# Pool normalises six batches, six projection buffers, and a reordered passage to the experts

**Profile.** How to read it: one execution, slowest core, us unless ns; L and a number is a source line. 1 busy time by engine, 2 the same in 40 slices (tenths; PEclk the granted TensorE clock), 3 DMA queues, 4 the chain that set the end, 5 groups by cost and what they waited for, 6 DMA issues and landing times.

```text
span 636.6 us, 18902 instructions
## 1 busy us (share of the span) xinstructions
PE 560.8 (88%) x6699; PEld 310.8 (49%) x6699; DVE 500.0 (79%) x1126; ACT 437.4 (69%) x771; POOL 329.4 (52%) x566
## 2 busy tenths in 40 slices
PE   2657899999999999999999999998879799899970
PEld 2321243343443343343343343342379799799970
DVE  4868899989789789789879879879737467766687
ACT  2552488878778788878878878878735555467761
POOL 4444111134456666666666667667137646755670
PEclk9887999999999999999999999999979899999995
DMA  7873300120120220220230130001123223232645
GB/s 206 310 221 115 103 29 6 44 64 12 40 63 18 63 69 17 61 71 15 54 80 15 48 86 16 26 20 32 40 63 84 59 60 86 80 90 64 197 133 169
DMA packets 51916, 48.24 MB, mean 76 GB/s; under 512 B 18688, under 2 KB 46384, under 8 KB 51104
## 3 DMA queue, kind: packets, MB, share of 16 engines
q1 hardware_dynamic: 44304, 36.27, 21.4%
q0 software_dynamic: 4320, 8.92, 4.3%
q10 hardware_dynamic: 3200, 1.84, 1.0%
HBM read 28.77 MB, written 16.53 MB: 71 GB/s over the span
## 4 chain that ended last, share of the span: by engine, by line
PE 64%; DVE 19%; ACT 6%; issue 4%; DMA 3%; POOL 2%; SPq 0%; DVEq 0%; POOLq 0%; ACTq 0%
PE ps L1049 15%; PE ps L1008 13%; PE ps L1039 11%; DVE neg_max L1353 10%; PE ps L1117 8%; PE ps L1128 8%; ACT P L1215 3%; ACT diag L1225 2%; PE ps L1076 1%; DMA Q<-y_rows 1%; PE ps L1091 1%; PE ps L1108 1%; DMA k_parts<-parts 1%; PE ps L1027 1%; DVE ln_stats L257 1%
## 5 line engine op out<-in xcount | busy, mean ns | idle before, releaser
L1353 DVE TENSOR_REDUCE neg_max<-ps 128x1 f32<-128x512 f32 x512 | 321.4, 684 | 55.3 <-PE ps L1008 53.1
L1215 ACT ACTIVATE P<-ps,zero 128x1024 f32<-128x1024 f32 x256 | 272.2, 1112 | 71.3 <-PE ps L1039 71.1
L1008 PE MATMUL ps<-K,Q 128*32 128x512 bf16 x2048 | 184.5, 384 | 5.2 <-DVE neg_max L1353 4.8
L1039 PE MATMUL ps<-Q,K 128*32 128x512 bf16 x2048 | 155.2, 379 | 7.7 <-ACT P L1215 5.9
L1049 PE MATMUL ps<-P,V 128*32 128x512 f32 x1024 | 133.2, 594 | 0.5 <-ACT P L1215 0.5
L1559 POOL DMA_INDIRECT y_rows<-P,to_now x71 | 74.3, 1047 | 72.0 <-DVE P L1405 35.2
L1008 PEld LDWEIGHTS ps<-K,Q 128*32 128x32 bf16 x2048 | 54.4, 95 | 110.2 <-DVE neg_max L1353 60.4
L1271 ACT ACTIVATE parts<-ps,parts 128x128 f32<-128x128 f32 x228 | 65.0, 373 | 40.5 <-PE ps L1117 40.5
L1039 PEld LDWEIGHTS ps<-Q,K 128*32 128x32 bf16 x2048 | 51.7, 96 | 77.9 <-issue 26.8
L771 POOL DMA_INDIRECT h_sorted<-diag,slot x64 | 65.0, 1015 | 28.0 <-POOL max_parts L79 12.5
L1117 PE MATMUL ps<-parts 128*128 128x128 f32 x456 | 62.6, 282 | 2.0 <-DVE parts L1386 1.5
(11 more groups left out here) (231 smaller groups left out, 600.5 us busy)
## 6 DMA issues: line engine op xcount, KB each, us to landing
Q<-q_parts SPq DMA_DIRECT2D x24, 384.0 KB
xs<-h_sorted SPq DMA_DIRECT2D x71, 65.0 KB
W<-w_t SPq DMA_DIRECT2D x2, 2048.0 KB, 10.9
q_parts<-parts SPq DMA_DIRECT2D x8, 384.0 KB, 3.2
Q<-y_rows SPq DMA_DIRECT2D x6, 512.0 KB, 4.2
diag<-att_u SPq DMA_DIRECT2D x128, 16.0 KB
Q<-max_parts SPq DMA_DIRECT2D x96, 4.0 KB, 1.7
out<-Q SPq DMA_DIRECT2D x6, 256.0 KB, 2.5
```

Source lines behind the costliest of these rows:

```text
L1008: ins = eng.matmul(ring_bank(*unit)[QUAD * q:QUAD * (q + 1), :], Q[buffer_of(g)][:, g % NG * G + j, at:at + QUAD], K[buffer_of(g)][:, 0, : ...
L1039: ins = eng.matmul(bank(2 * u + j)[QUAD * q:QUAD * (q + 1), :], K[p][:, 1, at:at + QUAD], Q[p][:, g % NG * G + 2 * u + j, :], start=True, ...
L1215: nc.scalar.activation(P[s % 2][:, 2 * u:2 * u + 2, :], bank(2 * u, 2).rearrange("p (j t) -> p j t", j=2), ACT.Exp, bias=zero[:], scale=SC ...
L1353: eng.tensor_reduce(neg_max[g % 2][:, j * T + s:j * T + s + 1], ring_bank("maximum", g, s, j), AX.X, ALU.max, negate=True).then_inc(ring_u ...
```

**Starting point.**

- time, median of 3 (lowest to highest): 638.59 us (637.37 to 639.97)
- the profiled execution: its own time, its span: 638.35 us, 636.6 us
- TensorE (PE) busy: 560.8 us, 88% of the span
- VectorE (DVE) busy: 500.0 us, 79%
- ScalarE (ACT) busy: 437.4 us, 69%
- GpSimd (POOL) busy: 329.4 us, 52%

**Reference program.**

```python
mod = (_silu(L0_c) @ L0_wmod).reshape(L0_c.shape[0], 6, 1, -1)
sa, ca, ga, sb, cb, gb = ...
h = _layernorm(x, axis=-1) * (1 + ca) + sa
x = x + ga * _L0_attn_ref(h, L0_attn_Wq, L0_attn_Wk, L0_attn_Wv)
h = _layernorm(x, axis=-1) * (1 + cb) + sb
x = x + gb * _L0_ffn_ref(h, L0_ffn_router_w, L0_ffn_w1, L0_ffn_b1, L0_ffn_w2, L0_ffn_b2)
# attention: softmax(q k^T / sqrt(8)) v, per head
# ffn: logits -> top 2 of 8 -> softmax of the two -> gelu(h w1 + b1) w2 + b2, mixed by weight
```

**Change tried.**

1. Projections: six sets of buffers in the place of four (the sets lie tighter in one tensor).
2. Loop: the normalisation of batches 0 to 5, four activations on ScalarE before, becomes four operations on Pool, right behind the root. Pool makes the rows ahead of the batch's route 1, and its route 2 moves a group later, beside route 3.
3. Passage: on VectorE batch 6's rows go ahead of the last operations of the first tile list; on TensorE its transposes and logits go some steps later, and its ranks and slots in among the first tiles; the queue makes the shift of the last group ahead of a regroup, and the last two regroups earlier in the tile loads.
4. Experts: batch 7's sums and heads come one tile later; its root is ahead of scatter 11; its normalisation goes from ScalarE to VectorE; batch 6's routes go from tiles 1, 3, 5, 7 to 2, 5, 14, 17.

```diff
-        SETS = 4
-        parts = [sb(f"parts{n}", [D, 2, 3, S], BF16) for n in range(SETS)]
+        SETS, SET = 6, 3 * (S + 128)
+        all_parts = sb("parts", [D, SETS * SET], BF16)
...
-        TURN_LATE, LOGITS_LATE = (GROUPS - 1, 0, 3), (GROUPS - 1, 1, 3)
+        TURN_LATE, LOGITS_LATE = (GROUPS - 1, 1, 1), (GROUPS - 1, 2, 3)
...
+        def normalized(eng, b):
+            eng.wait_ge(rstd2_own, START + (b + 1) * NEWTON_OPS)
+            if b >= 2:
+                eng.wait_ge(rows_own, START + (b - 1) * ROWS_OPS)
+            for n in range(b * T, (b + 1) * T):
+                eng.tensor_scalar(xn2[b % 2][:, n - b * T, :], X[:, n, :], rstd2[:, n:n + 1], shift2[:, n:n + 1],
+                                  ALU.mult, ALU.add).then_inc(xn2_done, 1)
...
+        ROUTE_SEVENTH_AT = {2: 0, 5: 1, 14: 2, 17: 3}
@@ on sync @@
-                    if g > 0 and g + 1 < GROUPS:
+                    if 0 < g < GROUPS - 2:
                         regroup(g - 1)
                     if g + 1 < GROUPS:
                         shift(g + 1)
+                    if g == GROUPS - 2:
+                        regroup(g - 1)
...
+                regroup(GROUPS - 2)
                 for t in range(NTILES):
                     load_tile(t)
-                    if t == XD // 2 - 1:
-                        regroup(GROUPS - 2)
-                    if t == XD - 1:
+                    if t == XD - 2:
                         regroup(GROUPS - 1)
@@ on tensor @@
                 values(GROUPS - 1, T - 1)
-                ranks(LAST - 1)
...
+                    if t == 1:
+                        ranks(LAST - 1)
...
-                    if t == 0:
+                    if t == 1:
                         turn_sums(LAST)
-                    if t == 2:
+                    if t == 3:
                         turn_heads(LAST)
-                    if t == 15:
+                    if t == 16:
                         turn_batch(LAST)
@@ on scalar @@
-                            if s == 0 and u == 1 and batch_at(g, 3) in IN_LOOP:
-                                normalize_rows(batch_at(g, 3), (0, 1))
-                            if s == 1 and u == 0 and batch_at(g, 3) in IN_LOOP:
-                                normalize_rows(batch_at(g, 3), (2, 3))
                 out_of_bank(GROUPS - 1)
-                ranks_out(LAST - 1)
...
-                    if t in (13, 14):
-                        normalize_rows(LAST, (2 * (t - 13), 2 * (t - 13) + 1))
@@ on vector @@
-                        normalized(LAST - 1)
+                        normalized(eng, LAST - 1)
                         rows(eng, LAST - 1)
+                        first_list(eng)
...
-                    if t == 1:
-                        slots(Chain(eng, slot_own, slot_ops(LAST - 1)), LAST - 1)
...
+                    if t == 0:
+                        slots(placed_first, LAST - 1, (0,))
+                    if t == 1:
+                        slots(placed_first, LAST - 1, (1, 2))
...
-                    if t in (13, 14):
-                        rows(eng, LAST, (t - 13,))
+                    if t == 13:
+                        normalized(eng, LAST)
+                    if t in (14, 15):
+                        rows(eng, LAST, (t - 14,))
@@ on gpsimd @@
                     if batch_at(g, 2) in IN_LOOP:
                         variance(eng, batch_at(g, 2))
                         newton_root(eng, batch_at(g, 2))
-                    if batch_at(g, 7) in EARLY:
-                        route(eng, batch_at(g, 7), 1)
+                        normalized(eng, batch_at(g, 2))
                     if batch_at(g, 3) in IN_LOOP:
                         rows(eng, batch_at(g, 3))
                     if batch_at(g, 7) in EARLY:
-                        route(eng, batch_at(g, 7), 2)
+                        route(eng, batch_at(g, 7), 1)
                     if batch_at(g, 8) in EARLY:
+                        route(eng, batch_at(g, 8), 2)
                         route(eng, batch_at(g, 8), 3)
...
                 for t in range(NTILES):
+                    if t == 11:
+                        newton_root(eng, LAST)
                     scatter(t)
-                    if t in (1, 3, 5, 7):
-                        route(eng, LAST - 1, (t - 1) // 2)
-                    if t == 10:
-                        newton_root(eng, LAST)
+                    if t in ROUTE_SEVENTH_AT:
+                        route(eng, LAST - 1, ROUTE_SEVENTH_AT[t])
```

More of the change, by code:

```diff
@@ L44 @@
     w_copied xsT_done xsT_out up_done gelu_done down_done y_out weight_own x_arrived0 x_arrived1 x_arrived2 x_arrived3
-    batch_loaded0 batch_loaded1 stored0 stored1 stored2 stored3 shift_loaded0 shift_loaded1 regrouped0 regrouped1 spare_filled filled
+    batch_loaded0 batch_loaded1 stored0 stored1 stored2 stored3 stored4 stored5 shift_loaded0 shift_loaded1 regrouped0 regrouped1 spare_filled filled
     tile_loaded0 tile_loaded1 tile_loaded2 tile_loaded3 tile_loaded4 tile_loaded5 tile_loaded6 tile_loaded7
@@ L219, in carved @@
             return part
-        in_diag, in_parts, in_Q, in_P = "d b k e -> d (b k e)", "d i k s -> d (i k s)", "p h s -> p (h s)", "p h s -> p (h s)"
-        SETS = 4
-        parts = [sb(f"parts{n}", [D, 2, 3, S], BF16) for n in range(SETS)]
+        in_diag, in_parts, in_Q, in_P = "d b k e -> d (b k e)", "d s -> d s", "p h s -> p (h s)", "p h s -> p (h s)"
+        SETS, SET = 6, 3 * (S + 128)
+        all_parts = sb("parts", [D, SETS * SET], BF16)
+        q_part = [all_parts[:, SET * n:SET * n + 3 * S].rearrange("d (i s) -> d i s", i=3) for n in range(SETS)]
+        kv_part = [all_parts[:, SET * n + 3 * S:SET * (n + 1)].rearrange("d (i s) -> d i s", i=3) for n in range(SETS)]
         vcol = [sb(f"vcol{n}", [128, T, QUAD]) for n in range(SETS)]
@@ L246, in part @@
         def part(b, n, i):
-            return parts[b % SETS][:, n, i, 0:WIDE[n]]
+            return (q_part, kv_part)[n][b % SETS][:, i, :]
         def rest_of(b, n):
@@ L265, in store @@
             eng.wait_ge(lo_done, START + (b + 1) * 2)
-            eng.dma_start(q_parts[b].rearrange("i d h t -> (d h) i t"), parts[k][:, 0, :, :]).then_inc(stored[k], 16)
-            eng.dma_start(k_parts[b], parts[k][:, KEYS_VALUES, :, 0:128]).then_inc(stored[k], 16)
+            eng.dma_start(q_parts[b].rearrange("i d h t -> (d h) i t"), q_part[k]).then_inc(stored[k], 16)
+            eng.dma_start(k_parts[b], kv_part[k]).then_inc(stored[k], 16)
         def normalize(eng, b, done, tokens):
@@ L510, in adaln_block @@
         to_now = [to_now_all[:, p:p + 1] for p in range(YD)]
[L511 to L514, removed]
+        fifth, HELD = NT * E, F + FC + D + FC * TS + TS
+        w1_now = [carved(all_parts, in_parts, HELD * p, F + FC + D) for p in range(HD - 1)] + [carved(P[1], in_P, fifth, F + FC + D)]
+        hid = [carved(all_parts, in_parts, HELD * p + 644, FC, TS) for p in range(HD - 1)] + [carved(P[1], in_P, fifth + 644, FC, TS)]
+        xsT = [carved(all_parts, in_parts, HELD * p + 1156, TS) for p in range(HD - 1)] + [carved(P[1], in_P, fifth + 1156, TS)]
         ys = [carved(P[0], in_P, D * p, D) for p in range(YD)]
@@ L526, in adaln_block @@
         X1_OPS, VAR_OPS, NEWTON_OPS, ROWS_OPS, GAP_OPS = 3, 8, 6, 3, 4
-        META_FIRST, META_SPLIT, META_PARTS = 19, 27, (4, 3, 2, 1, 2, 1, 2, 4)
+        META_RUNS, META_FIRST, META_SPLIT, META_PARTS = 14, 19, 27, (4, 3, 2, 1, 2, 1, 2, 4)
         META_ALL = META_SPLIT + sum(META_PARTS)
@@ L801, in full_tiles, with first_list @@
             own.link(eng.tensor_tensor(ge, ge, step[:, None, 0:E].to_broadcast([128, n, E]), ALU.mult))
+            assert own.at == META_RUNS
+        def first_list(eng):
+            own, n = Chain(eng, meta_own, META_RUNS), TILES[0]
+            ge = passed_by[:, 0:n * E].rearrange("p (u i) -> p u i", i=E)
             own.link(eng.tensor_reduce(tile_of[:, 0:n], ge, AX.X, ALU.add))
@@ L957, in _ @@
                 for k in range(SETS):
-                    eng.wait_ge(stored[k], START + B // SETS * STORES)
+                    eng.wait_ge(stored[k], START + tiles_at(k, SETS, B) * STORES)
                 eng.wait_ge(op_set, START + 5)
@@ L1216, in exponentials @@
                                          ACT.Exp, bias=zero[:], scale=SCALE).then_inc(exp_done, 1)
[L1218 to L1226, removed]
                 def copy_sums(b, turned):
@@ L1300, in _ @@
                                 ranks_out(batch_at(g, 5))
-                            if (g, s, u) == (GROUPS - 1, 1, 0):
+                            if (g, s, u) == (GROUPS - 1, 2, 0):
                                 turned(LAST - 1)
-                            if (g, s, u) == (GROUPS - 1, 2, 1):
+                            if (g, s, u) == (GROUPS - 1, 3, 1):
                                 logits_out(LAST - 1)
@@ L1318, in _ @@
                     gelu(t)
-                    if t == 2:
+                    if t == 0:
+                        ranks_out(LAST - 1)
+                    if t == 3:
```

(31 more changed lines are left out.)

**Estimate beforehand.** TensorE was taken to bound the loop and the experts, so only its idle time could be won. The terms 4 + 5 + 1 + 1.5 + 2.5 + 0.5 gave 14.5 us less, hence 624; forecast 625.5 us, range 620 to 632.

**Outcome.** New time over old: 0.9773, so faster.

The changed kernel takes 624.23 us, the median of 9 runs (622.57 to 627.69); the kernel before took 639.24 us over 10 runs. The ratio is 0.9773, with a 95% interval of 0.9751 to 0.9795: 15.0 us less, inside the forecast range and 1.3 us from the forecast. The profiled execution of the changed kernel took 628.51 us, with a span of 626.6 us.

What follows compares the result with a forecast made beforehand.

Steps and rivals of the forecast that it cites:

- The loop: Attention loop: ScalarE's normalisation, 1.9 us a batch, goes away; of TensorE's 5.1 us of waits for exponentials, 4 us come back.
- Pool's late splits: Loop, on Pool: splits of the maxima start up to 1 us and 1.4 us late in two groups, at no cost.
- The forecast's way to a slower kernel: Loop: late splits reach the scores, 2.3 us in each of six batches, 642 us; any slower outcome was given 0.03.
- The passage: Passage from loop to experts: three TensorE waits of 1.7, 1.7 and 2.8 us addressed, 5 us of these 6.2 counted.
- the last shift: Passage: the last shift waits 1.7 us behind a regroup, one of the three waits addressed.
- The other row: Passage: transposes of batch 6 wait 1.7 us behind the tile list, one of the three waits addressed.
- The regroups: Passage term: the turned sums wait 2.8 us behind the late regroup, one of the three waits addressed.
- 1.5 us of clock: Tiles after the 2.8 us wait: granted clock is near half for some; a shorter wait should give 1.5 us.
- Slots and ranks among the tiles: First expert tiles: slots and ranks moved in among the tiles give 1 us.
- Tiles 11 to 13: Expert tiles: Pool's route backlog holds the root, TensorE idle 3.4 us; two routes fewer ahead give 2.5 us.
- The projections: Projections: the change gives 0.5 us, ScalarE's single wait for a store being 0.6 us.

**Why the prediction came out near, and where its steps missed.**

The main cause of the 15.0 us is TensorE's idle time in three places, taken away by three separate moves. Two of them are among the expert tiles: the queue issuing the last regroups earlier with the sums turned a tile later, and batch 7's normalisation moved from ScalarE to VectorE. With both of those and the new order of Pool's routes undone together the kernel took 635.6 us instead of 624.2, so they hold about 11 us. The third is in the attention loop: with the normalisation of batches 0 to 5 alone put back on ScalarE the kernel took 629.8 us, so it holds 4 to 6 us.

**The loop: forecast 4 us, measured 5.6 us between the medians.** The mechanism was right and the term somewhat small at most. TensorE's wait for late exponentials (5.1 us in seven places before) was 0.8 us in one after, and came back to exactly 5.1 us in seven with the work back on ScalarE. The traces give 4.4 us for the loop with the change and 5.5 for its undoing.

**Pool's late splits: forecast 1 and 1.4 us late in two groups of each batch, at no cost, and there was none.** In two of four groups the split of the maxima now starts right behind Pool's own work, the normalisation in one and the top two in the other. ScalarE had the maxima out at 255.67 and 280.22 us and the splits started at 256.36 and 281.21, 0.7 and 1.0 us later, where it had been 0.2. The second in Pool's timeline after:

```profile
280.71 0.30 POOL L749 TENSOR_SCALAR chosen<-rank 128x32 f32<-128x32 f32 x1
281.21 0.28 POOL L76 CAST max_parts<-neg_max_T 16x128 bf16<-16x128 f32 x1 [0.20 <-POOL chosen L749]
```

No matmul in the loop is seen to wait for the shifted operand. The forecast's way to a slower kernel, 642 us by splits that reach the scores, did not happen. Pool does the operation in 450 ns, ScalarE did it in 483; VectorE needs 343. The Trainium skill, in "GPSIMD Engine Reference" ("Engine selection"), has GpSimd about two times slower than VectorE on operations with two inputs and near line rate with one; on this one-input operation the trace has 1.3 times.

**The passage: forecast 5 us of its 6.2 us of waits; for two of the three this step was too large.** The forecast took 3.4 us of waits inside the last attention group as time to be had, and about 1 us came of them. From the last turned maxima to the last exponential it took 20.3 us before and 19.1 to 19.2 us in the three traces of the new passage where the granted clock stayed at 1.00; four others, the changed kernel's own among them, had 0.92 there and took 20.6 to 20.7 us, so a dip of the clock costs more than the passage gives.

One row was also read wrongly. The 1.7 us of the last shift were put down to a regroup ahead of it on the queue; the queue had been through with that regroup at 439.65 us and stood 2.3 us for Pool's split of the maxima, behind six scatters. The wait went, and what the traces show as its cause is that the split ended at 439.02 us instead of 441.97, ahead of two of the scatters. The reordered queue can have given little of it: that regroup could have been issued by 439.2 us, an estimate from ScalarE's result at 435.9 us and 3.3 us of issues. No run undid one of the two alone.

The other row, TensorE's wait for batch 6's rows, grew from 1.7 to 2.4 us, as TensorE now comes to it sooner. The rows ended at 447.6 us instead of 448.5, though VectorE was free for them 1.5 us sooner, since it then waited 0.7 us for Pool's root, at 444.9 us in both traces. The forecast had not asked what VectorE would wait for next.

**The regroups: forecast 2.8 us less a bit, and 1.5 us of clock; undone alone they cost 4.2 us.** This was right in kind. The sums were turned 31.5 to 31.8 us behind the last turned maxima in all three traces with the old queue order (31.2 us in the changed kernel, with no wait and a tile's work further on), as the queue had five issues of 3.3 us in all behind another regroup and eight tile loads of some 0.9 us each. The Trainium skill ("Trainium Kernel Development and Optimization", "Key Constraints") says that issuing from several queues at once saves only the sequencer's issue time. Issue time is what the traces show on the path here: the 3.3 us of a regroup. Because TensorE waits at the sums for the queue, the 1 us that it gains in the passage is lost again there when the regroups are late, so by this reading it is contained in the 4.2 us and does not come on top. That the clock falls behind such a wait is seen in the trace where the whole wait stands: 4.1 us of idle, then rounds of eight matmuls of 1.85 and 1.91 us, then 1.06 us. The Trainium skill, in "TensorE: Matmul & The Clock Gate" ("What's actually happening"), has an idle state of 1.2 GHz and a busy one of 2.4 GHz for this clock. The trace agrees: the slow rounds, at a granted clock of 0.52, take 1.8 times as long as the fast one.

**Slots and ranks among the tiles: forecast 1 us; not seen by itself.** The waits of 0.4 and 0.4 us for VectorE's copies at the first tiles became one of 1.3 us, since the top two of batch 6 now ends later, at 459.2 us instead of 457.2. With this and the passage together, TensorE starts the first tile's second layer 26.6 us behind the last turned maxima at full clock, against 27.5 before: 0.9 us for both.

**Tiles 11 to 13: forecast 2.5 us, by two routes fewer ahead of the root. Right wait, but its cause was at best a part.** With the old order of routes and root put back alone the kernel took 624.1 us, no change in the median; at like clocks a cost of up to some 2 us is not excluded, but the forecast's wait of TensorE did not come back (1.1 us there). With the normalisation put back on ScalarE as well it took 628.4, and TensorE waited 4.0 us there again. What counts is how late the root is asked for. ScalarE reaches its place at tile 13 about two tiles ahead of VectorE's, as the activations run two tiles ahead of the results: 51.5 against 56.0 us behind the last turned maxima, with the root 58.3 to 58.6 us behind it. ScalarE waited 7.1 us and held the activations of the tiles; VectorE waited 2.3 us and held little. Whether ScalarE with the new routes would have cost less was not run: in the changed kernel the root ends 56.3 us behind the mark, 2 us sooner.

**The projections: forecast 0.5 us; with four sets again the kernel took 623.2 us,** so the two sets more bring nothing.

**The sum.** 14.5 us were forecast as the sum and 13.1 as the likeliest outcome, and 15.0 measured. That they are so near is in part luck, for errors cancel: for the passage, slots and ranks, and the clock behind the sums 7.5 us were forecast, of which the regroups' 4.2 are shown, 3.3 too much, and 0.5 too much for the projections; the loop gave 1.6 us more and batch 7's normalisation 1.7 us more than forecast. Single undoings give 5.6, 4.2 and 4.2 us, 14.0 in all, but the last two together give 11.4, and 5.6 and 11.4 are 2.0 more than the whole change. The medians are not good enough for such a sum: the runs of these kernels had different mean clocks, and each figure is uncertain by 2 to 3 us. Taken as ratios to the kernel before, which ran beside each, the loop's part is 4.0 us and the two moves among the tiles 10.5, together 14.5.

**What to carry to other kernels.**

When a wait ends at an engine that is itself about to wait, removing the first wait can move much of the idle time on: here 3.4 us of such waits gave about 1 us. Ask of each row of waits what its releaser would wait for next, as with the transposes, the rows and the root; and where a transfer is late, look at what its queue waited for, not only at what stands ahead of it. A late input may be cheaper to ask for later, on an engine that stands behind in the pipeline, than to make earlier; here some two tiles of position were worth about 4 us, and the earlier root on Pool at most half of that. On a queue that executes its issues in order, count the issues that stand ahead of the transfer that someone waits for.

**What was not expected of the hardware.**

One kernel's time goes roughly with its mean granted TensorE clock: 0.961 at 627.7 us, its slowest timed run, and 0.972 at 622.6 us, its fastest. In the profiled executions the first 68 us alone differ by 4 us at mean clocks of 0.72 and 0.86, in code that four other traces run through in about the shorter time. The same 19.2 us of passage take 1.5 us more in four of seven traces, at a mean clock of 0.92. A single profile against a single profile would have given this change 10 us instead of 15.
